# Other steps enter the order at every second turn of the deformable convolution, and partial-array steps adjoin

**Profile.** The page is one execution under the profiler, slowest core; times in us unless marked ns, Lnnn a source line. Parts: engine busy times, 40 slices in busy tenths (PEclk is TensorE's granted clock), DMA queues, the critical chain, the costliest instruction groups (busy, mean ns, idle before and its releaser), DMA issues. The chain is left out here.

```text
span 5060.7 us, 80271 instructions
## 1 busy us (share of the span) xinstructions
PE 4807.8 (95%) x26864; PEld 2652.8 (52%) x26864; DVE 4323.9 (85%) x11040; ACT 2344.3 (46%) x5584; POOL 2260.6 (45%) x2311
## 2 busy tenths in 40 slices
PE   7889999999999999999999999999999999988999
PEld 4545554555545555455554555545555455544555
DVE  6848898888988889888898888988888988888887
ACT  2244444344443444434444344443444444455766
POOL 0004444444444444444444444444444444446776
PEclk9999999999999999999999999999999999999999
DMA  5447888888798788978889788897878978889999
GB/s 180 151 152 258 278 287 306 299 276 282 267 331 281 268 287 276 333 270 272 285 277 334 261 277 286 282 338 252 288 272 282 337 254 275 271 285 382 382 398 363
DMA packets 490804, 1446.79 MB, mean 286 GB/s; under 512 B 47380, under 2 KB 117404, under 8 KB 490140
## 3 DMA queue, kind: packets, MB, share of 16 engines
q0 software_dynamic: 331776, 1208.11, 68.1%
q1 hardware_dynamic: 158620, 233.55, 13.0%
HBM read 1309.08 MB, written 132.39 MB: 285 GB/s over the span
## 5 line engine op out<-in xcount | busy, mean ns | idle before, releaser
L883 POOL DMA_INDIRECT G<-table,IDX x2304 | 2259.7, 981 | 2759.5 <-DVE V L1566 2023.9
L902 PE MATMUL ps<-VT,s_wconv 128*128 128x512 f32 x4608 | 2253.2, 612 | 45.7 <-DVE R L1343 38.2
L1566 DVE SCALAR_TENSOR_TENSOR V<-G,WT,V 128x256 f32<-128x256 f32 x4320 | 1892.8, 479 | 115.8 <-DVE V L1566 4.1
L1283 ACT ACTIVATE VT<-ps 128x512 f32<-128x512 f32 x1152 | 686.4, 596 | 2209.5 <-PE ps L1122 2182.4
L902 PEld LDWEIGHTS ps<-VT,s_wconv 128*128 128x128 f32 x4608 | 817.2, 192 | 854.5 <-issue 816.4
L1553 DVE SCALAR_TENSOR_TENSOR V<-G,WT 128x256 f32<-128x256 f32 x2304 | 1010.1, 478 | 161.6 <-ACT G L1269 117.5
L1269 ACT ACTIVATE G<-G,WT 128x256 f32<-128x256 f32 x1872 | 850.8, 499 | 59.0 <-DMA G<-table,IDX 58.4
L1122 PEld LDWEIGHTS ps<-s_ident,V 128*128 128x128 f32 x4320 | 539.2, 142 | 646.5 <-issue 643.3
L1303 DVE TENSOR_TENSOR E<-ps,s_band 128x512 f32<-128x512 f32 x1024 | 648.2, 681 | 221.6 <-PE ps L964 141.9
L1122 PE MATMUL ps<-s_ident,V 128*128 128x128 f32 x4320 | 656.0, 275 | 46.1 <-DVE V L1566 45.3
L940 PE MATMUL ps<-XN,s_wqk 128*128 128x512 f32 x1024 | 485.0, 602 | 13.1 <-ACT XN L1182 12.4
(11 more groups left out here) (109 smaller groups left out, 2979.7 us busy)
## 6 DMA issues: line engine op xcount, KB each, us to landing
table<-E SPq DMA_DIRECT2D x256, 256.0 KB, 7.1
G<-table,IDX POOLq DMA_INDIRECT x2304
X<-in_x SPq DMA_DIRECT2D x64, 512.0 KB, 7.8
G<-in_x SPq DMA_DIRECT2D x56, 512.0 KB, 4.4
x<-X SPq DMA_DIRECT2D x56, 512.0 KB, 6.9
R<-x SPq DMA_DIRECT2D x56, 512.0 KB
out<-R SPq DMA_DIRECT2D x56, 512.0 KB, 6.6
out<-X SPq DMA_DIRECT2D x8, 512.0 KB, 7.5
```

Source lines behind the costliest of these rows:

```text
L883: e.indirect_dma_start(G[a % NG][:, :], None, T[b % 2], bass.IndirectOffsetOnAxis(ap=IDX[:, col:col + 1], axis=0)).then_inc(d_g[a % NG], 16)
L902: mm = e.matmul(CV[oh][:, :], s_wconv[:, h, t, oh * P:(oh + 1) * P], VT[U % 2][:, h, :], start=(t == 0 and h == 0), stop=(t == 8 and h == 1))
L1283: e.activation(VT[U % 2][:, :, 2 * P * pair:2 * P * (pair + 1)], BK[banks.place[use]][:, :].rearrange("p (h n) -> p h n", h=2), ACT.Copy). ...
L1566: e.scalar_tensor_tensor(vt[:, :], gt[:, q * C:(q + 1) * C], WT[:, col, q:q + 1], vt[:, :], ALU.mult, ALU.add).then_inc(lerp[q - 1], 1)
```

**Old kernel.**

- time, median of 3 (lowest to highest): 5066.16 us (5065.26 to 5069.52)
- profiled execution: its own time, its span: 5062.49 us, 5060.7 us
- granted TensorE clock: 0.990
- TensorE matmul busy: 4807.8 us (95%)
- VectorE busy: 4323.9 us (85%)
- ScalarE, GpSimd busy: 2344.3 us, 2260.6 us
- contraction matmuls (L902) busy, idle before them: 2253.2 us, 45.7 us
- transposes of the turns (L1122) busy, idle before them: 656.0 us, 46.1 us
- TensorE waiting for VectorE's interpolation (V) at L1122: 45.3 us, 69 times
- for VectorE's residual add (R, X) at L902: 38.2 us, 20 times, and 5.6 us, 6 times
- for VectorE's products E at L979, L1013, L1032: 24.9, 19.8, 10.2 us
- for ScalarE's KP (L1061), ACX (L1013), LS (L989), XN (L940): 23.3, 18.1, 13.5, 12.4 us

**Reference program.**

```python
# layer 0: x = x + layer0(gn(x))
qkv = jnp.einsum('oc,bchw->bohw', w_qkv, x)
q, k_, v = jnp.split(qkv, 3, axis=1)                 # 4 heads of 64
logits = jnp.einsum('bhdl,bhdkl->bhkl', q_flat, k_patch)      # 3x3 neighbours
attn = jax.nn.softmax(logits, axis=2)
kernel = jnp.einsum('hkc,bhcl->bhkl', w_kg_g, cat) + b_kg
out = alpha * (kernel . v_patch) + beta * (attn . v_patch)
out = jnp.einsum('oc,bchw->bohw', w_proj, out)
# layer 1: x = x + layer1(gn(x)), a modulated deformable 3x3 convolution
om = conv3x3(x, w_off) + b_off                       # 18 offsets, 9 masks
v = sum of four gathered corners, each with its bilinear weight; v = v * sigmoid(mask)
return jnp.einsum('bckhw,ock->bohw', v, w)
```

**Patch.**

`fill` is called after every lerp of an even number and after the turn behind every odd one, so turns stand in pairs on TensorE, with twice as much of the front between two pairs. While `spread` is on (images 1 to 7), most empty steps between dependent steps give way to `apart`, which holds a stream until `gaps` has counted on, and `whole_first` moves whole-array steps ahead of partial-array ones inside one part.

```diff
--- before.py
+++ after.py
@@ -43,6 +43,7 @@
 COLLECT, TURN = 3, 2
 NFIRST, NCONST = 9, 8
 NST, ST = 6, 4
+GAP = 28
 LATE_LEAD, LATE_PACE = 110, 440
 
 
@@ -85,21 +86,34 @@
     return late(b, NB) and m % 2 == 1
 
 
+def opened(m):
+
+
+    return m % 2 == 1
+
+
 def offsets_fill(b, c, NB):
 
 
     return c + NCH if late(b, NB) else c
+
+
+IDLE, HELD = ("idle",), ("held",)
 
 
 def alternate(*streams):
     streams = list(streams)
     while streams:
+        moved = False
         for g in list(streams):
             step = next(g, "end")
             if step == "end":
                 streams.remove(g)
-            else:
+            elif step != HELD:
+                moved = True
                 yield step
+        if streams and not moved:
+            yield HELD
 
 
 def together(*steps):
@@ -111,17 +125,46 @@
     return [t for s in steps for t in (s[1] if s[0] == "together" else (s,))]
 
 
+def whole_first(part):
+
+
+    TILED, WHOLE = ("s", "ext", "sel", "pv", "om"), ("n.mean", "n.var", "qkv", "lt", "soft.turn", "proj", "tp", "ot")
+    part = list(part)
+    for i, s in enumerate(part):
+        if s[0] == "lt" or (s[0] == "qkv" and s[3] > 0):
+            to = i
+            for k in range(i - 1, -1, -1):
+                if part[k][0] in TILED:
+                    to = k
+                elif part[k][0] in WHOLE:
+                    break
+            if to < i and any(t[0] in TILED for t in part[i + 1:]):
+                part.insert(to, part.pop(i))
+    return part
+
+
 def order_of_steps(NB):
 
 
 
-    IDLE = ("idle",)
     have_kv, have_logits, have_x1 = set(), set(), set()
     offsets_run = [False]
+    gaps = [0]
+    spread = [False]
 
     def hop(n):
         for _ in range(n):
             yield IDLE
+
+    def apart(n, first):
+
+
+        if not spread[0]:
+            yield from hop(first)
+            return
+        until = gaps[0] + n
+        while gaps[0] < until:
+            yield HELD
 
     def norm(j, b):
 
@@ -159,11 +202,11 @@
             else:
                 for hp in range(2):
                     yield ("s", b, c, par, hp)
-        yield from hop(COLLECT)
+        yield from apart(1, COLLECT)
         yield ("ext", b, c)
         have_logits.add((b, c))
         yield ("lg.out", b, c)
-        yield from hop(TURN)
+        yield from apart(1, TURN)
         yield ("lt", b, c)
 
     def soften(b, c):
@@ -173,7 +216,8 @@
             yield from hop(CHAIN)
         for kind in ("soft.max", "soft.exp", "soft.mix", "soft.turn", "soft.out"):
             yield (kind, b, c)
-            yield from hop(CHAIN if kind == "soft.mix" and c in (0, NCH - 2) else HOP if kind == "soft.mix" and c == NCH - 1 else 0)
+            if kind in ("soft.mix", "soft.out"):
+                yield from apart(1, 0 if kind == "soft.out" else CHAIN if c in (0, NCH - 2) else HOP if c == NCH - 1 else 0)
 
     def last_scores(b, c):
 
@@ -198,19 +242,16 @@
                 continue
             for of in (OWN, BORDER):
                 yield ("sel", b, c, of, hp)
-
-                yield from hop(NEXT if c == NCH - 1 else 0)
         if b == 0:
             yield from hop(2 + alone)
             yield together(*(("pv", b, c, hp) for hp in range(2)))
             return
+        yield from apart(1, 1 + alone)
         for hp in range(2):
-            yield from hop(1 + alone)
             yield ("pv", b, c, hp)
 
     def project(b, c):
-        for _ in range(PROJ):
-            yield IDLE
+        yield from apart(1, PROJ)
         for oh in range(2):
             yield ("proj", b, c, oh)
             for _ in range(ADD - 1):
@@ -279,7 +320,7 @@
             yield ("load_x", b + 1, c - 1)
 
     def weights(b, c):
-        yield IDLE
+        yield from apart(1, 1)
         yield ("ot", b, c)
         yield ("w.pos", b, c)
         yield ("w.exp", b, c)
@@ -329,7 +370,11 @@
 
     sets = (have_kv, have_logits, have_x1)
     before = [set(v) for v in sets]
-    total = sum(weigh(s) for s in front(1))
+    spread[0] = True
+    total = 0
+    for s in front(1):
+        total += weigh(s)
+        gaps[0] = total // GAP
     for v, old in zip(sets, before):
         v.clear()
         v.update(old)
@@ -340,13 +385,17 @@
 
         def fill(n, done):
             step = 0
+            part = []
             while done < lead + n * pace // (4 * UNITS) and step < BURST * pace // (4 * UNITS):
                 s = next(fr, None)
                 if s is None:
                     break
-                steps.append(s)
+                if s == HELD and len(part) > 0 and part[-1] == HELD:
+                    break
+                part.append(s)
                 step += weigh(s)
                 done += weigh(s)
+            steps.extend(whole_first(part))
             return done
 
         def scale(m):
@@ -359,15 +408,20 @@
         done = fill(0, done)
         for m in range(PAIRS):
             steps.append(("lerp", b, m))
-            done = fill(2 * m + 1, done)
+            if opened(m - 1):
+                done = fill(2 * m + 1, done)
+                gaps[0] += 1
             steps.append(("turn", b, m - 1))
             if m > 0:
                 steps.append(("gather", b, 2 * (m - 1) + NG, 2 * m + NG))
             scale(m + 2)
-            done = fill(2 * m + 2, done)
+            if opened(m):
+                done = fill(2 * m + 2, done)
         steps.append(("turn", b, PAIRS - 1))
         steps.append(("conv.end", b))
-        steps.extend(fr)
+        for s in fr:
+            gaps[0] += s == HELD
+            steps.append(s)
     return singly(steps)
```

**Predicted.** The prediction took TensorE to bound the kernel. From 5066 us it took 48 for fewer stretches and 40 for removed waits, and added 40 for new waits: 5018 us, range 4960 to 5085.

**Outcome.** New time over old: 1.0448, so slower.

| | before | after |
|---|---|---|
| time, median (lowest to highest) | 5063.87 us (5060.96 to 5069.52, 8 runs) | 5291.19 us (5282.83 to 5298.64, 8 runs) |
| ratio, 95% interval | | 1.0448 [1.0437, 1.0459] |
| span of the profiled execution | 5060.7 us | 5296.1 us |
| TensorE busy, not busy | 4807.8, 252.9 us | 4835.2, 460.9 us |
| mean granted TensorE clock | 0.990 | 0.973 |

What follows compares the result with a forecast made beforehand.

Steps and rivals of the forecast that it cites:

- What bounds the kernel: Whole kernel: TensorE bounds it, busy 4807.8 of 5060.7 us at a granted clock of 0.99, against 4323.9 us for VectorE.
- The gain from fewer partial-array stretches: TensorE's order, images 1 to 7: 13 stretches a chunk become 8.5, each costing 0.19 us, so 48 us less.
- The waits that a whole gap should remove: TensorE's waits for earlier steps (E, KP, ACX, LS, XN), some 120 us: a whole gap between dependent steps removes perhaps 40.
- The new waits: TensorE: adjoining score steps run out of six banks and paired turns want two interpolations at once; 40 us more.
- The strongest way to slower: Bunched score steps stall TensorE by 0.75 us in 200 of 504 gaps, 150 us, no other wait removed: about 5168 us.

**Why the prediction was wrong.**

The forecast was 5018 us, at most 5085, and the time was 5291.19 us, against 5063.87 before. The main cause of the measured outcome is the pairing of the turns (a turn is the contraction of an earlier unit and the transposes of this pair). With it alone put into a kernel that has only the changed empty steps, the time went from 5126.66 to 5344.89 us; with it alone taken out of the changed kernel, from 5291.19 to 5171.20 us. Two turns in a row leave TensorE nothing to do while the second one's interpolation, or the residual add, is still queued on VectorE behind the products of the other steps.

- **What bounds the kernel** (TensorE, busy 95% of the span): right. Of the 235 us by which the span grew, 208 are new idle time of TensorE, while the busy time of VectorE rose by 5 us.
- **The gain from fewer partial-array stretches** (0.19 us each, 4.5 fewer a chunk, 48 us): right in mechanism and near in size, with some luck. The price holds over the whole trace. The counts were off, 13 and 8.5 stretches a chunk against 10.9 and 6.0 in the orders (613 and 334 in all), but their difference nearly came out: 279 fewer, 53 us. Leaving whole-array steps in place made 49 stretches more, and the median was 11.3 us higher, which agrees, within a spread of 16 us.
- **The waits that a whole gap should remove** (40 of some 120 us, for E, KP, ACX, LS and XN): right for the steps that are held, and wrong for the sum. The waits for E at the ext and pv steps, for LS and for ACX fell from 66.7 to 26.4 us; with the holding undone and the pairs kept they were 99 us. The 40 us had no working, so that they came out so well is luck. But the steps that are not held lost more: those at the sel steps for E rose from 19.8 to 43.3 us, those for KP from 23.3 to 36.7 us, those for XN from 12.4 to 26.2 us. All together went from 122 to 133 us. The wait at the sel steps was misread: they do not read E, they wait for a PSUM bank that VectorE has yet to empty, and the change holds no step for that.
- **The new waits** (40 us for bunching and for two interpolations wanted at once): this is the step that failed. The waits of the turns for V, R and X rose by 187 us, from 89 to 276 us. The prediction named the mechanism and gave it a fifth of its size, without a working; the one load of VectorE that it gives is the mean, 4323.9 of 5060.7 us, which seems to leave time to spare. What counts is its order. VectorE waits for TensorE's score matmuls with interpolations behind them in its program, and pays that back just where two turns stand together. Moving only the interpolation of every even turn ahead of the other steps, with TensorE's order untouched, took the wait for V from 172 to 31 us and the time from 5291 to 5215 us. That accounts for 76 of the 120 us that went when the pairs alone were undone; the rest was not taken apart.
- **What the sum left out**: the clock, and the empty steps. A stall of 2.61 us in the changed kernel was followed by a granted clock of 0.50, and the ext step behind it took 2.85 instead of 1.95 us. Time at 1.2 GHz went from some 101 to 286 us by the mean clocks 0.990 and 0.973, and I estimate that 55 to 80 us of the time come from it, at least as much as the 53 us gained from fewer stretches. (The first figure goes by ten executions of the changed kernel, 16 us more span for 54 us more at 1.2 GHz; the second by the busy time, which rose by 27 us where it should have fallen by 53.) This is an estimate; no kernel was run with the waits and without the clock's fall. And the change strikes out or moves some empty steps, 13 fewer an image: with only that left of it, the kernel took 5126.66 us, 62 us more than before.
- **The strongest way to slower** was bunched score steps that run out of banks, 5168 us. The score steps waited 1.3 us for products before and after. It was the sel steps that ran out of banks, 24 us more than before; most of the loss came from the turns themselves.

**What to carry to other kernels.**

Where two engines that both work in program order hand data to each other, count for each position what the waiting engine still has to do before the data is wanted, and not the mean loads: filler between two consumers hides the producer, and taking it away there and doubling it elsewhere is not neutral. Count what a change of TensorE's array mode costs (0.19 us a stretch here, 53 us in all) against what the new stalls cost together with the slow clock behind them; a saving in the first is soon lost to the second. Before a wait is put into a sum, look at what the waiting instruction reads and writes: a wait for an input and a wait for a bank are not of one kind. When an order is changed in several ways at once, run the parts: one of them, the striking out of 13 empty steps an image, looked like tidying and cost 62 us.

**What the runs showed of the hardware.**

A short stall can be followed by half the clock: after a stretch with 1.39 of 4 us busy, the granted clock was 0.77, 0.50 and 0.88 in the next three stretches of 2 us, though TensorE was busy for all of them. The same instructions took 2.85 instead of 1.95 us there, and four contraction matmuls that ran wholly at 0.50 took 3.42 instead of 1.72 us. An engine's idle time can so be followed by a longer busy time of the same instructions, and the two have to be read together.

Between the eight kernels of this study, the mean granted clock went with the idle time of TensorE only in part: 0.990 at 253 us idle, 0.985 at 298, 0.981 at 347, 0.973 at 404 and 461, 0.977 at 464, 0.973 at 482 and 0.976 at 498 us. Past some 400 us, more idle time no longer meant a lower clock. The ten executions of the changed kernel alone ranged from 0.972 to 0.977. The kernel with 404 us idle, the changed one with the interpolation of every even turn moved ahead on VectorE, has the same order on TensorE and the same mean clock, yet was busy for 4808.3 instead of 4835.2 us, so the mean clock alone does not say what the slow stretches cost.

Entering and leaving a partial-array stretch cost 0.10 and 0.09 us: four contraction matmuls took 1.82 us behind one against 1.72 us, and four transposes 0.53 us ahead of one against 0.44 us, over some 900 turns of the kernel before.
